# Cross attention with its small loads, context splits and projection jobs dealt out anew

## The chip, the cores and the metric

The kernel runs as one program on one core of a Trainium2 chip. The metric is the device time of one launch in microseconds (us). The core has five engines with programs of their own that meet only at semaphores: TensorE (PE in the profile; its weight loads are PEld), VectorE (DVE), ScalarE (ACT), GpSimd (POOL) and SyncE (SP, which issues most of the transfers). For this kernel a measurement tells a change from no change at about 0.3%.

## The reference, cut to what matters

Three stages run one after the other on an input x of 8 batches of 64 rows of 512: a cross attention over 1601 context rows per batch, a self-attention with relative positions, and a low-rank attention with a mixture of experts. Only the first is changed:

```python
q = split_heads(layernorm(x) @ WQ.T + WQ_b)      # 8 batches, 16 heads, 64 rows, 32 wide
k = split_heads(ctx @ WK.T + WK_b)               # 8 batches, 16 heads, 1601 rows, 32 wide
v = split_heads(ctx @ WV.T + WV_b)
scores = q @ k.T / sqrt(32)
scores = where(mask == 0, 1e-9, scores)
out = softmax(scores) @ v                        # then the output projection
```

## The kernel before, in words

**Query stage** (`query_stage`, lines 128 to 233). The queries of all batches are computed transposed into the tile qT, 128 rows (features of a chunk) by 4 chunks by 512 columns (batch and position). Each chunk is written to a scratch tensor in HBM as soon as ScalarE has added its bias (lines 169 to 171), 256 KB each. The first three quarters of batch 0's context are loaded in this stage too. The stage ends with a barrier over all engines.

**Split operands.** Every product in the cross attention is made of three f16 matmuls over a high and a low half: ScalarE writes the high half (a copy to f16), VectorE the low half (the rest). The context of a batch comes in four quarters of 402 columns through three slots of `ctx_raw`; quarter j is split by `context_high` (ACT, line 116) and `context_low` (DVE, line 124). This is step ("C", j) in the order of work, for the next batch.

**Jobs.** A K job projects one key chunk c (128 features, two head pairs) for one quarter j: 12 matmuls of 402 columns. A V job projects one tile kt of 128 context rows to values: 12 matmuls of 512 columns. A batch has 16 K jobs and 13 V jobs. Jobs write into a ring of three PSUM banks; ScalarE and then VectorE empty each bank (lines 501, 505, 582), and the job three places on waits for the second of them (line 729). Jobs marked with ' are those of the next batch.

**Pairs and iterations.** A batch has 8 pairs of heads, and one iteration (function `iteration`, line 252) serves one pair p. Its steps, which each engine takes in this one order and of which each engine does its own part, are:

- O(p-2): ACT scales and stores the pair's output (line 540)
- S(p): TensorE computes the scores, 24 half-height matmuls, two at a time (line 702); ACT copies them out (line 515)
- L(p-1): DVE writes the low half of the probabilities of the pair before, and the reciprocal of their sum (lines 582, 631, 634)
- M(p): DVE applies the mask and takes the row maximum (lines 614 to 619)
- jobs 0 and 1, with `early` steps between them
- E(p): ACT takes exponentials (line 523), then `middle` steps, then job 2
- H(p): ACT writes the high half of the probabilities (line 531), then the other jobs
- PV(p-1): TensorE multiplies the transposed probabilities of the pair before by the values, 39 matmuls of 64 columns (line 718, recorded at 675)

**Transposes.** SyncE turns each half of the probabilities by a DMA transpose (`turn`, line 438), one for the high half after H(p) and one for the low half after L(p). PV(p) waits for both. All of SyncE's transfers go out in one written order (`body`, line 451): in each iteration p first the low half of pair p-1, then the high half of pair p, then, by p, the output store (p = 1), a context quarter of the next batch (p = 0, 1, 2 and 4) and `small` and `mask` of the next batch (p = 3). `small` loads a batch's queries from scratch into both halves of the partitions of `q_raw` with four transfers of 64 KB. The mask is two transfers of 400 KB.

**Order of the work.** `batch_steps` (line 270) writes the order out by hand, with a form for the first batch, six in the middle and the last. In the middle batches iterations 0 to 7 hold these jobs: K V K V; V V V; K K K K; K K K K; V' V' V'; V' V' V'; K' K' K' V'; K' K' K' V'. The context splits are `middle` steps of iterations 3, 4 and 5 and an `early` step of iteration 6. The last batch has two K jobs in each of iterations 2 to 5 and none in 6 and 7.

Of the kernel before, what the change touches and what calls it, by code (L numbers as in the profile page):

```python
# [9 lines left out]
F32 = mybir.dt.float32  # L10
# [9 lines left out]
P = 128  # L20
# [107 lines left out]
def query_stage(nc, io, keep):  # L128


    with ExitStack() as ctx:
# [24 lines left out]
        with nc.Block() as block:  # L156

            @block.sync
            def _(sp):
# [9 lines left out]
                for c in range(NK):  # L169
                    sp.wait_ge(q_ready, c + 1)  # L170
                    sp.dma_start(io["qT"][:, c, :], qT[:, c, :]).then_inc(keep["q_out"], 16)
# [80 lines left out]
def iteration(p, jobs, early=(), middle=(), start=False):  # L252
# [6 lines left out]
            + list(middle) + list(jobs[2:3]) + [("H", p)] + list(jobs[3:]) + product)  # L259
# [10 lines left out]
def batch_steps(first, more):  # L270


    if first:
        out = (keys_of(3, 0) + [("C0", NC - 1)] + keys_of(3, 1) + [("Q0",), ("A0",)] + keys_of(0, 2, 3)
               + iteration(0, keys_of(0, 0, 1) + keys_of(1, 2) + values_of(0) + keys_of(1, 3) + values_of(1, 2, 3, 4), start=True)
               + iteration(1, values_of(5, 6, 7, 8, 9, 10, 11, 12), start=True))
    else:
        out = (iteration(0, keys_of(1, 2) + values_of(8) + keys_of(1, 3) + values_of(9))
               + iteration(1, values_of(10, 11, 12)))
    if not more:  # L280
        for p, (c, j) in enumerate(((1, 0), (2, 2), (2, 0), (3, 2)), 2):
            out += iteration(p, keys_of(c, j, j + 1))
        return out + iteration(6, []) + iteration(7, []) + [("O", NP - 2), ("L", NP - 1), ("PV", NP - 1), ("O", NP - 1)]
    out += iteration(2, keys_of(1, 0, 1) + keys_of(2, 0, 1))
    out += iteration(3, keys_of(2, 2, 3) + keys_of(3, 2, 3), middle=[("C", 0)])
    out += iteration(4, values_of(0, 1, 2, mark="'"), middle=[("C", 1)])
    out += iteration(5, values_of(3, 4, 5, mark="'"), middle=[("C", 2)])
    out += iteration(6, keys_of(0, 0, 1, 2, mark="'") + values_of(6, mark="'"), early=[("C", 3)])
    out += iteration(7, keys_of(3, 0, mark="'") + keys_of(0, 3, mark="'") + keys_of(3, 1, mark="'") + values_of(7, mark="'"),
# [38 lines left out]
def cross_attention(nc, io, keep):  # L328

    with ExitStack() as ctx:  # L330
# [90 lines left out]
        with nc.Block() as block:  # L421
# [6 lines left out]
            def _(sp):  # L428
                def small(b):
                    for odd in range(2):  # L430
                        for rows in range(2):
                            sp.dma_start(q_raw[rows * S:(rows + 1) * S, odd], io["qT"][odd * S:(odd + 1) * S, :, bass.ds(b * S, S)]).then_inc(q_in, 16)
# [18 lines left out]
                def body(a):  # L451
                    b = a.b
                    if a.first:
# [3 lines left out]
                        sp.wait_ge(keep["q_out"], 16 * NK)  # L457
# [1685 lines left out]
```

## Time and profile before

| | us |
|---|---|
| median of 3 timed runs (lowest, highest) | 1395.19 (1392.55, 1396.2) |
| the profiled execution | 1388.2 |
| its span, first to last instruction | 1386.0 |
| PE busy in the span | 1196.5 (86%) |
| DVE busy | 898.9 (65%) |
| ACT busy | 833.2 (60%) |

The cross attention takes the first 805 us of the span. A row of a timeline reads: start in us, duration in us, engine, line, operation, output<-input with its shape, how many instructions were merged, and in brackets how long the engine was idle before it and what released it. A merged PE row runs from the first start to the last end of its matmuls, and ends overlap the next start by about 0.15 us.

### The profile page before, as it was taken

How to read it: one execution, taken by the hardware profiler on the slowest of the kernel's cores; microseconds unless marked ns; L12 is line 12 of the kernel's file. 1: busy time of each engine (PE TensorE's matmuls, PEld its weight loads, DVE VectorE, ACT ScalarE, POOL GpSimd, SP SyncE). 2: the span in 40 equal slices, each digit the busy share in tenths (PEclk: the TensorE clock that was granted, in tenths of full speed). 3: DMA queues.
4: the chain of work that ended last, by engine and by line, in shares of the span. 5: the costliest groups of instructions: out<-in, count | busy, mean ns of one | idle time of the engine just before them, and what ended most of it. 6: DMA issues, size and time to landing. Idle time of an engine off the chain costs nothing. (4 is left out here: it accounts for less than half of the span.)

```text
span 1386.0 us, 26616 instructions
## 1 busy us (share of the span) xinstructions
PE 1196.5 (86%) x11338; PEld 762.7 (55%) x11338; DVE 898.9 (65%) x1365; ACT 833.2 (60%) x994; POOL 74.0 (5%) x41
## 2 busy tenths in 40 slices
PE   5898998998989989989898648977366799999995
PEld 2444554555555545545454324845244778888883
DVE  5446756666667557666575525355678899999982
ACT  3445866667667667676676614303044578888872
POOL 0000000000000000000000000021011101111110
PEclk9999999999999999999999869888687799999998
DMA  6327466576584665664854570610124599999982
GB/s 238 88 61 153 75 150 124 104 133 124 108 168 79 150 113 107 134 128 100 168 88 80 100 264 5 169 46 1 38 81 179 179 334 369 364 366 362 365 294 46
DMA packets 305845, 216.11 MB, mean 156 GB/s; under 512 B 238000, under 2 KB 264240, under 8 KB 305584
## 3 DMA queue, kind: packets, MB, share of 16 engines
q1 hardware_dynamic: 303424, 208.92, 57.2%
q0 software_dynamic: 2304, 5.51, 2.0%
q8 instruction: 89, 1.46, 0.4%
q14 instruction: 28, 0.23, 0.1%
HBM read 148.34 MB, written 12.58 MB: 116 GB/s over the span
## 5 line engine op out<-in xcount | busy, mean ns | idle before, releaser
L675 PE MATMUL x_ring<-wv_s,ctx_s 128*128 128x512 f16 (+1 forms) x1248 | 279.9, 381 | 0.0
L675 PE MATMUL x_ring<-ctx_s,wk_s 128*128 128x402 f16 x1536 | 270.6, 334 | 3.8 <-DVE ctx_s L124 2.3
L1623 DVE SCALAR_TENSOR_TENSOR e_w<-e_raw,e_w 128x2048 f16<-128x2048 f32 x90 | 204.2, 2286 | 27.7 <-ACT e_w L1619 27.7
L675 PEld LDWEIGHTS x_ring<-ctx_s,wk_s 128*128 128x128 f16 x1536 | 146.9, 98 | 125.0 <-issue 16.8
L675 PEld LDWEIGHTS x_ring<-wv_s,ctx_s 128*128 128x128 f16 (+1 forms) x1248 | 122.1, 99 | 148.4 <-issue 9.1
L1619 ACT ACTIVATE e_w<-e_raw 128x2048 f16<-128x2048 f32 x90 | 169.5, 1902 | 0.0
L1831 PE MATMUL e_ps<-e_outT,e_w 128*128 128x128 f16 x2880 | 165.6, 220 | 2.6 <-DVE e_w L1623 1.4
L1831 PEld LDWEIGHTS e_ps<-e_outT,e_w 128*128 128x128 f16 x2880 | 163.5, 99 | 3.3 <-DVE e_w L1623 1.6
L675 PE MATMUL x_ps_o<-x_v,x_probT 128*128 128x64 f16 (+1 forms) x2496 | 91.3, 199 | 63.0 <-issue 38.8
L582 DVE SCALAR_TENSOR_TENSOR x_v<-x_ring,x_v 128x512 f16<-128x512 f32 (+1 forms) x104 | 71.5, 688 | 101.0 <-ACT x_v L505 101.0
L675 PEld LDWEIGHTS x_ps_o<-x_v,x_probT 128*128 128x128 f16 (+1 forms) x2496 | 87.2, 102 | 82.2 <-issue 59.3
L582 DVE SCALAR_TENSOR_TENSOR x_prob_s<-x_prob,x_prob_s 128x1601 f16<-128x1601 f32 x64 | 116.6, 1823 | 21.6 <-ACT x_prob_s L531 21.6
L505 ACT ACTIVATE x_v<-x_ring 128x512 f16<-128x512 f32 (+1 forms) x104 | 61.8, 595 | 108.7 <-PE x_ring L675 108.7
L515 ACT ACTIVATE x_prob<-x_ps_s,x_shift 128x1608 f32<-128x1608 f32 x64 | 102.5, 1602 | 36.0 <-PE x_ps_s L702 35.6
L615 DVE CUSTOM_DVE_ANT_0 x_prob<-x_prob,x_mask 128x1601 f32<-128x1601 f32 x64 | 117.0, 1828 | 0.0
L523 ACT ACTIVATE x_prob<-x_prob,x_negmax 128x1601 f32<-128x1601 f32 x64 | 103.9, 1623 | 5.2 <-DVE x_negmax L619 4.5
L531 ACT ACTIVATE x_prob_s<-x_prob 128x1601 f16<-128x1601 f32 x64 | 98.2, 1535 | 0.2
L124 DVE TENSOR_TENSOR ctx_s<-ctx_raw,ctx_s 128x1608 f16<-128x1608 f32 x32 | 58.5, 1831 | 53.6 <-ACT ctx_s L116 53.6
L1831 PE MATMUL e_ps<-e_w,e_gT 128*128 128x512 f16 x360 | 83.3, 389 | 7.1 <-issue 3.8
L702 PE MATMUL x_ps_s<-x_kT_late,x_q_s 64*128 64x402 f16 x384 | 83.6, 354 | 0.0
L540 ACT ACTIVATE x_out_b<-x_ps_o,x_rtotal 64x32 f32<-64x32 f32 x128 | 36.1, 282 | 55.1 <-PE x_ps_o L675 53.5
L702 PE MATMUL x_ps_s<-qT,x_q_s 64*128 64x402 f16 x288 | 62.8, 354 | 0.0
(257 smaller groups left out, 1305.2 us busy)
## 6 DMA issues: line engine op xcount, KB each, us to landing
e_raw<-in_w SPq DMA_DIRECT2D x90, 1024.0 KB, 7.4
ctx_raw<-in_ctxT SPq DMA_DIRECT2D x32, 804.0 KB, 5.8
x_mask_raw<-in_mask SPq DMA_DIRECT2D x16, 400.2 KB, 5.2
x_q_raw<-scratch_qT SPq DMA_DIRECT2D x32, 64.0 KB, 3.0
x_probT<-x_prob_s SPq DMA_TRANSPOSE x128, 4.0
scratch_q_rel<-p_x SPq DMA_DIRECT2D x8, 256.0 KB, 3.8
scratch_q_rel<-p_attnT SPq DMA_DIRECT2D x8, 256.0 KB, 3.9
q_rel<-scratch_q_rel SPq DMA_DIRECT2D x4, 512.0 KB, 6.9
```

The source lines that it names most:

```text
L124: ins.tensor_tensor(ctx_s[:, 1, :, cols], keep["ctx_raw"][:, j % CTX_SLOTS], ctx_s[:, 0, :, cols], ALU.subtract).then_inc(keep["ctx_ready" ...
L505: nc.scalar.activation(v[0:n, half, 0, kt, :], bank[0:n, :], ACT.Copy, scale=V_SCALE / W_SCALE).then_inc(job_hi, 1)
L515: nc.scalar.activation(prob[:, k, :].rearrange("p (c n) -> p c n", n=KC), ps_s[:, :, 0:KC], ACT.Identity, bias=shift[:]).then_inc(scores_r ...
L523: nc.scalar.activation(prob[:, k, 0:KEYS], prob[:, k, 0:KEYS], ACT.Exp, bias=negmax[:, k:k + 1], scale=SCALE / W_SCALE, accum_out=total[:, ...
L531: nc.scalar.activation(prob_s[:, k, 0, 0:KEYS], prob[:, k, 0:KEYS], ACT.Copy, scale=P_SCALE).then_inc(p_hi, 1)
L582: return nc.vector.scalar_tensor_tensor(out=out, in0=psum, scalar=scale, in1=hi, op0=op, op1=ALU.subtract)
L615: nc.vector.tensor_tensor_reduce(out=prob[:, k, 0:KEYS], in0=prob[:, k, 0:KEYS], in1=mask01[:], scale=1.0, scalar=LOWEST, op0=ALU.mult, op ...
L675: last = nc.tensor.matmul(out, a(i), b(j), start=(start and n == 0), stop=(stop and n == 2))
L702: last = nc.tensor.matmul(ps_s[:, j, 0:KC], q_s[row:row + S, i, 2 * p:2 * p + 2, :].rearrange("p h s -> p (h s)"), keys_at(c, k, j)[row:ro ...
L1619: self.nc.scalar.activation(self.part(n, 0), self.raw[:, n % RAW], ACT.Copy, scale=W_SCALE).then_inc(self.w_hi, 1)
L1623: self.nc.vector.scalar_tensor_tensor(out=self.part(n, 1), in0=self.raw[:, n % RAW], scalar=W_SCALE, in1=self.part(n, 0), op0=ALU.mult, op ...
L1831: last = nc.tensor.matmul(to, a(i), b(j), start=(start and n == 0), stop=(stop and n == 2))
```

## The change

The scratch tensor for the queries gets a second axis, and the store waits for all four chunks and then writes each half of the partitions twice, so that a batch's queries are one transfer of 128 partitions afterwards. `iteration` gets a place `late`, behind all jobs and ahead of PV. The four context splits go there, in iterations 2 to 5. One V' job more is done ahead of a batch (tiles 0 to 8 instead of 0 to 7), key job (1, 0) moves from iteration 2 to the end of iteration 1, and the other jobs follow. On SyncE the fourth context quarter moves from p = 4 to p = 3, and the loads of queries and mask from p = 3 to p = 5. The last batch has jobs K K; K K; K K; K in iterations 2 to 5, and V V K in iteration 1.

```diff
-                for c in range(NK):
-                    sp.wait_ge(q_ready, c + 1)
-                    sp.dma_start(io["qT"][:, c, :], qT[:, c, :]).then_inc(keep["q_out"], 16)
+                sp.wait_ge(q_ready, NK)
+                for odd in range(2):
+                    for rows in range(2):
+                        sp.dma_start(io["qT"][rows * S:(rows + 1) * S, odd, :, :],
+                                     qT[odd * S:(odd + 1) * S, :, :]).then_inc(keep["q_out"], 16)
...
-def iteration(p, jobs, early=(), middle=(), start=False):
+def iteration(p, jobs, early=(), middle=(), late=(), start=False):
...
-            + list(middle) + list(jobs[2:3]) + [("H", p)] + list(jobs[3:]) + product)
+            + list(middle) + list(jobs[2:3]) + [("H", p)] + list(jobs[3:]) + list(late) + product)
...
-               + iteration(0, keys_of(0, 0, 1) + keys_of(1, 2) + values_of(0) + keys_of(1, 3) + values_of(1, 2, 3, 4), start=True)
-               + iteration(1, values_of(5, 6, 7, 8, 9, 10, 11, 12), start=True))
+               + iteration(0, keys_of(0, 0, 1) + keys_of(1, 2) + values_of(0) + keys_of(1, 3) + values_of(1, 2, 3, 4, 5), start=True)
+               + iteration(1, values_of(6, 7, 8, 9, 10, 11, 12) + keys_of(1, 0), start=True))
     else:
-        out = (iteration(0, keys_of(1, 2) + values_of(8) + keys_of(1, 3) + values_of(9))
-               + iteration(1, values_of(10, 11, 12)))
+        out = (iteration(0, keys_of(1, 2) + values_of(9) + keys_of(1, 3) + values_of(10))
+               + iteration(1, values_of(11, 12) + keys_of(1, 0)))
     if not more:
-        for p, (c, j) in enumerate(((1, 0), (2, 2), (2, 0), (3, 2)), 2):
-            out += iteration(p, keys_of(c, j, j + 1))
+        out += iteration(2, keys_of(1, 1) + keys_of(2, 2)) + iteration(3, keys_of(2, 3, 0)) + iteration(4, keys_of(2, 1) + keys_of(3, 2))
+        out += iteration(5, keys_of(3, 3))
         return out + iteration(6, []) + iteration(7, []) + [("O", NP - 2), ("L", NP - 1), ("PV", NP - 1), ("O", NP - 1)]
-    out += iteration(2, keys_of(1, 0, 1) + keys_of(2, 0, 1))
-    out += iteration(3, keys_of(2, 2, 3) + keys_of(3, 2, 3), middle=[("C", 0)])
-    out += iteration(4, values_of(0, 1, 2, mark="'"), middle=[("C", 1)])
-    out += iteration(5, values_of(3, 4, 5, mark="'"), middle=[("C", 2)])
-    out += iteration(6, keys_of(0, 0, 1, 2, mark="'") + values_of(6, mark="'"), early=[("C", 3)])
-    out += iteration(7, keys_of(3, 0, mark="'") + keys_of(0, 3, mark="'") + keys_of(3, 1, mark="'") + values_of(7, mark="'"),
+    out += iteration(2, keys_of(1, 1) + keys_of(2, 0, 1, 2), late=[("C", 0)])
+    out += iteration(3, keys_of(2, 3) + keys_of(3, 2, 3) + values_of(0, mark="'"), late=[("C", 1)])
+    out += iteration(4, values_of(1, 2, 3, mark="'"), late=[("C", 2)])
+    out += iteration(5, values_of(4, 5, 6, mark="'"), late=[("C", 3)])
+    out += iteration(6, keys_of(0, 0, 1, 2, mark="'") + values_of(7, mark="'"))
+    out += iteration(7, keys_of(3, 0, mark="'") + keys_of(0, 3, mark="'") + keys_of(3, 1, mark="'") + values_of(8, mark="'"),
                      early=[("Q",)], middle=[("A",)])
...
                 def small(b):
-                    for odd in range(2):
-                        for rows in range(2):
-                            sp.dma_start(q_raw[rows * S:(rows + 1) * S, odd], io["qT"][odd * S:(odd + 1) * S, :, bass.ds(b * S, S)]).then_inc(q_in, 16)
+                    sp.dma_start(q_raw[:], io["qT"][:, :, :, b * S:(b + 1) * S]).then_inc(q_in, 16)
...
                         if p == SLOTS and a.more:
+                            sp.wait_ge(ctx_ready[0], b + 2)
+                            load_context(sp, io, keep, b + 1, NC - 1, 0)
+                        if p == 4 and not a.first:
+                            sp.wait_ge(out_stored, 16 * b)
+                            sp.sem_inc(out_free, 1)
+                        if p == 5 and a.more:
                             sp.wait_ge(q_ready, b + 1)
                             small(b + 1)
                             sp.wait_ge(mask_ready, b + 1)
                             mask(b + 1)
-                        if p == 4:
-                            if not a.first:
-                                sp.wait_ge(out_stored, 16 * b)
-                                sp.sem_inc(out_free, 1)
-                            if a.more:
-                                sp.wait_ge(ctx_ready[0], b + 2)
-                                load_context(sp, io, keep, b + 1, NC - 1, 0)
```

## Rows read from the trace of the kernel before

**Rows 1.** Who TensorE waited for, 60 to 743 us: us in total, times, longest.

```profile
PE x_ps_o L675 <- issue: 29.1, 8, 4.5
PE x_ps_o L675 <- DVE x_v L582: 9.8, 7, 1.4
```

**Rows 2.** TensorE's timeline in batch 2 (its batch starts at 270 us).

```profile
280.29 1.31 PE L675 MATMUL x_ps_o<-x_v,x_probT 128*128 128x64 f16 x39 [1.41 <-DVE x_v L582]
282.67 8.33 PE L675 MATMUL x_ring<-ctx_s,wk_s 128*128 128x402 f16 x48
...
304.66 7.94 PE L675 MATMUL x_ring<-wv_s,ctx_s 128*128 128x512 f16 x36
316.44 2.24 PE L675 MATMUL x_ps_o<-x_v,x_probT 128*128 128x64 f16 x39 [3.83 <-issue]
...
336.31 2.75 PE L675 MATMUL x_ring<-wv_s,ctx_s 128*128 128x512 f16 x12
```

**Rows 3.** SyncE's timeline in the same batch, iterations 2 and 4.

```profile
284.68 7.90 SPq L444 DMA_TRANSPOSE x_probT<-x_prob_s  x2
...
305.56 3.08 SPq L432 DMA_DIRECT2D x_q_raw<-scratch_qT  x4
...
309.97 7.14 SPq L444 DMA_TRANSPOSE x_probT<-x_prob_s  x2
```

**Rows 4.** Issue to landing of single transposes: those issued at 309.97, 284.68 and 333.30.

```profile
DMA to landing us min/median/max: 6.4/6.4/6.4
...
DMA to landing us min/median/max: 7.0/7.0/7.0
...
DMA to landing us min/median/max: 3.8/3.8/3.8
```

**Rows 5.** Stretches: length, busy of PE, PEld, DVE, ACT, POOL, granted clock, DMA.

```profile
129.00:132.40 3.40, 3.40 (x47) 2.66 (x49) 1.18 (x3) 0.57 (x2) 0.00 (x0) 0.50 1.03 176
...
687.90:691.30 3.40, 3.40 (x42) 2.08 (x38) 1.14 (x3) 0.57 (x2) 0.00 (x0) 0.50 1.01 180
371.90:375.30 3.40, 1.99 (x50) 1.62 (x51) 1.96 (x2) 2.59 (x4) 0.00 (x0) 1.00 0.04 9
```

**Rows 6.** ScalarE's timeline, iteration 5 into 6 of batch 2.

```profile
325.92 1.62 ACT L523 ACTIVATE x_prob<-x_prob,x_negmax 128x1601 f32<-128x1601 f32 x1
...
327.54 1.53 ACT L116 ACTIVATE ctx_s<-ctx_raw 128x1608 f16<-128x1608 f32 x1
...
329.45 1.54 ACT L531 ACTIVATE x_prob_s<-x_prob 128x1601 f16<-128x1601 f32 x1
```

**Rows 7.** VectorE's timeline in the same stretch.

```profile
329.10 1.83 DVE L124 TENSOR_TENSOR ctx_s<-ctx_raw,ctx_s 128x1608 f16<-128x1608 f32 x1 [2.35 <-ACT ctx_s L116]
...
331.45 1.82 DVE L582 SCALAR_TENSOR_TENSOR x_prob_s<-x_prob,x_prob_s 128x1601 f16<-128x1601 f32 x1
...
333.51 1.83 DVE L615 CUSTOM_DVE_ANT_0 x_prob<-x_prob,x_mask 128x1601 f32<-128x1601 f32 x1
...
335.45 0.62 DVE L582 SCALAR_TENSOR_TENSOR qT<-x_ring,bias_k,qT 128x402 f16<-128x402 f32 x1
```

**Rows 8.** Who TensorE waited for in the last batch, 743 to 806 us.

```profile
PE x_ps_o L675 <- DMA x_probT<-x_prob_s: 13.0, 2, 7.5
PE x_ps_o L675 <- issue: 9.7, 5, 3.4
```

**Rows 9.** TensorE's timeline at the start of the cross attention.

```profile
32.43 6.28 PE L675 MATMUL x_ring<-ctx_s,wk_s 128*128 128x402 f16 x36 [1.52 <-PEq L156]
...
45.88 0.33 PE L702 MATMUL x_ps_s<-x_kT_wrap,x_q_s 64*128 64x402 f16 x1 [2.70 <-DVE x_kT_late L582]
```

**Rows 10.** Issue to landing of the context quarter issued at 32.39 and of batch 0's mask halves (37.21, 37.86).

```profile
DMA to landing us min/median/max: 5.1/5.1/5.1
...
DMA to landing us min/median/max: 4.7/5.2/5.8
```

**Rows 11.** SyncE's timeline at the start of the cross attention.

```profile
34.57 2.60 SPq L432 DMA_DIRECT2D x_q_raw<-scratch_qT  x4
```

More of the change, by code:

```diff
@@ L456, in body @@
                             load_context(sp, io, keep, 0, j, j % SLOTS)
-                        sp.wait_ge(keep["q_out"], 16 * NK)
+                        sp.wait_ge(keep["q_out"], 64)
                         small(0)
@@ L493, in queries @@
                 def queries(b):
-                    act.wait_ge(q_in, 64 * b + 64)
+                    act.wait_ge(q_in, 16 * b + 16)
                     for h in range(4):
@@ L2134 @@
         io[name] = nc.dram_tensor("in_" + name, value.shape, mybir.dt.from_np(value.dtype), kind="ExternalInput").ap()
-    io["qT"] = nc.dram_tensor("scratch_qT", (P, NK, T), F32, kind="Internal").ap()
+    io["qT"] = nc.dram_tensor("scratch_qT", (P, 2, NK, T), F32, kind="Internal").ap()
     io["attn"] = nc.dram_tensor("scratch_attn", (B, S, D), F32, kind="Internal").ap()
```

## The prediction

> **What bounds the kernel now.** I read the page first (TensorE is busy for 86% of the span), then TensorE's waits, its timeline, and SyncE's, ScalarE's and VectorE's timelines where it stands still. Up to 743 us the cross attention is bound by TensorE, with two stalls in each batch. [Rows 1] hold both. The value evacuation takes 9.8 us in 7 waits of 1.4: PV(0) stands right behind the last V job, and waits for ScalarE and VectorE to empty it (the 1.41 in [rows 2]). The other row has 29.1 us in 8 waits. Seven of them (28.3 us) are the wait of PV(3) at the end of iteration 4, 3.83 us in [rows 2]; the eighth is a single 0.8 in iteration 2.
>
> What PV(3) waits for is seen on SyncE [rows 3]. VectorE has the low half of pair 3 ready at 306.9. SyncE is then issuing four query loads (305.56, 3.08 us) and the mask, and issues the transpose at 309.97. It lands 6.4 us later [rows 4], at 316.4, where PV starts. A transpose with nothing ahead lands in 3.8 [rows 4]. So this one is 3.1 us late in issue and 2.6 in flight, behind the mask's bytes.
>
> Each such stall also costs clock. TensorE's granted clock is 0.50 behind it, its lower level, 1.2 GHz [rows 5]. Nine stretches of about 3.4 us like the first two rows of [rows 5] follow the seven stalls (two after batches 0 and 4). PE's busy time times what is missing from the clock is 1.7 in five of them (3.40 x 0.50) and 1.3, 1.4, 1.4 and 1.0 in the four that are partly idle or partly at full clock: 13.6 us in all. The 1.41 stall leaves the clock at 1.00 (third row of [rows 5]).
>
> **What the change removes.** (1) Queries and mask leave iteration 4 and VectorE's chain there is no later: 28.3 us, and the clock's 13.6. (2) K job (1, 0) stands between V job 12 and PV(0), 2.08 us of matmuls (8.33 / 4 in [rows 2]) over a wait of 1.41: 9.8 us in batches 0 to 6. (3) The 0.8 of iteration 2 is counted below with its successor: 0.8. (4) The last batch. Its iterations 2 to 7 are bound by the chain scores, softmax, transpose, PV, with 13.0 and 9.7 us of waits [rows 8]; a K job fewer saves nothing there. Its scores of pair 2 come 2.0 us earlier (the 1.41 stall, and a K for a V job, 0.57), those of pair 3 by 1.1, since the high half of pair 1 now waits for one job more. The end follows the later of both: 1.5 us. Sum 54.0.
>
> **What it adds.** I take each iteration's scores as time 0. Scores end at 1.1, a V job is 2.65 (7.94 / 3) and a K job 2.08 [rows 2], PV is 1.25 to the next scores. So PV is wanted at 9.1 in an iteration of three V jobs, 9.5 of four K, 10.0 of three K and a V.
>
> *One V job more ahead of the last batch.* The work up to the last batch's tail holds 2.65 us more, in the part that TensorE bounds: 2.7.
>
> *Iteration 2, batches 1 to 6.* In iteration 1 the third job is now the last, and H(1) stands behind its evacuation: H(1) ends 0.85 after the scores of iteration 2 instead of 0.6 before. Behind it on SyncE stand the transpose (1.5), the store and the context quarter (0.6 each), and then the low half of pair 1, issued near 4.0. In batch 2 it is issued at 3.1 (284.68) and lands 7.0 later, behind the context quarter [rows 3, 4]; I take 6.6, between that and the 6.4 behind a mask. 4.0 + 6.6 = 10.6 against 9.5: 1.1 us in each of six batches, 6.6. The ends are nothing and 2.
>
> *The late splits, iterations 3 to 6, batches 0 to 6.* This is the largest unknown. In a 3-job iteration ScalarE and VectorE now form a loop. ScalarE from the start of E: E, job 2, H, split is 5.07 us (325.92 to 329.45 + 1.54 in [rows 6], where it is the same four in another order). VectorE then: split to low half 1.75, low half to mask 2.06 (331.45 to 333.51), mask to next E 2.06 [rows 7]. Sum 11.0 us, where the iteration has 10.3 us of TensorE work. Before, the split lay ahead of job 2, in time in which ScalarE waited for TensorE (2.35 us of idle before the low split in [rows 7]); now it comes after H, and H after job 2, which ends at 9.1.
>
> Followed from iteration to iteration: split 0 ends on ScalarE 0.8 into iteration 3, its low half 2.7, L(2) 4.6, M(3) 6.8. Job 0's bank is free at 7.4; the fourth job wants it at 7.35, a stall of 0.2. In iteration 4, L(3) ends at 4.7, and its transpose lands at 8.6 (3.8 and 0.1), before 9.1: no stall. Split 2 ends 2.2 into iteration 5, its low half 4.05, L(4) 5.9, landing 9.8 against 9.1: 0.7. In iteration 6, L(5) ends at 5.85 and M(6) at 8.1, so job 0's bank is free at 8.75, where before it was free 7.0 in (335.45 + 0.62 in [rows 7]; the V job starts at 336.31 [rows 2]). The fourth job starts at 8.8 instead of 7.3: 1.5. That moves PV(5) to 11.4. Queries (one issue, at most 1) and mask (1.25) go out at 2.3 to 4.4, the low half at 5.9; at the 6.4 of a transpose right behind a mask it lands at 12.3, at 3.8 plus part of the mask at 10.9. I take 11.4, no further stall. Sum 0.2 + 0.7 + 1.5 = 2.4 per batch, 16.8 in seven. The ends are 0 (the two engines overlap more than I string together) and 4 per batch, 28.
>
> *The start.* Before, three of four query stores are gone when the last leaves at 31.7, and the query loads start at 34.57 [rows 11]. Now all four leave after it, and each half of the partitions is written twice: 2.1 MB instead of 0.26. The barrier at the end of the stage (the 1.52 in [rows 9]) waits for their issue, 1.2 us. Batch 0's last context quarter and the query loads stand behind the bytes. The two mask halves, 64 partitions and 0.41 MB each, land at 41.9 and 43.6 (37.21 + 4.7, 37.86 + 5.8, [rows 10]), 0.41 MB in 1.7 us. At that rate the store takes 9.0 us and lands at 42.7, 8 later than before; draining half as fast again it would take 6.0. The context quarter, now 5.1 from issue to landing [rows 10], comes 4.5 to 8.5 later, and with it the last key job and the first scores, now at 45.88 [rows 9]. With a longer low clock for one job (up to 1) less 1.9 for three query issues saved [rows 11]: 7 us, between 4 and 10.
>
> The two mask halves are also where the Trainium skill has a rule against this change: SBUF — State Buffer, section "Door 1: The DMA port swizzle", has 64 partitions reach only half of the 16 ports. By its 435 GB/s for all ports the store would take 9.6 us and the start cost 8; the mask's rate here, some 240 GB/s, lies near the rule's half.
>
> The rest (256-byte pieces of the query load, the bytes of masks and contexts, the stages behind 805 us) is as before: 0.
>
> **The sum.** Removed 54.0, added 2.7 + 6.6 + 16.8 + 7.0 = 33.1, so 20.9 us less. The profiled execution of before is 1388.2 with a span of 1386.0: 1367.3 with 1365.1. The median of the runs shown is 1395.19, 0.5% above that execution, and the execution lies below the lowest of the three; by the same ratio 1374 us.
>
> **The rivals.**
>
> *The late splits cost nothing, and iteration 2 no more than before.* For it: VectorE is busy for 65% only, and in a 3-job iteration the two engines have 8 to 9 us of work for 10.3. Against it: the order is fixed, and the loop above goes through both. Saved 54.0 - 2.7 - 7.0 = 44.3, time 1351 after scaling. With half of them 1362.
>
> *The clock still falls once in each batch.* For it: iteration 5 and 6 now have stalls close together, where before there was one long one. Against it: 1.41 us alone left the clock at 1.00 [rows 5]. It costs the 13.6 again: 1388. The Trainium skill has such a case: TensorE: Matmul & The Clock Gate, section "A second HAM failure mode: psum-queue depth-cycling", says that an engine that idles briefly and often between groups of matmuls swings between both clocks. No row here shows short stalls in a row before the last batch.
>
> *Slower: the stall only moves.* PV(5) takes the place of PV(3): SyncE issues queries and mask behind H(5), which now ends later in its iteration than H(3) did, and the low half of pair 5 stands behind the mask's bytes and waits as long as that of pair 3 does. Price 28.3 + 13.6, less the 10.5 of the bank stall (7 x 1.5) that it would hide: 31.4 over the sum, 1398.7, after scaling 1406 us. It decides when the low half of pair 5 lands later than 15 us into iteration 6; by the rows it lands at 12.3 at worst, as one query issue replaces four.
>
> *No change.* All upper ends at once (6 us more in iteration 2, 11 in the late splits, 3 at the start): 1394. Or the queries' single load or the store does not do what it says; that costs in the start alone.
>
> **How the numbers follow.** The forecast has 0.55, the splits for free (or half) 0.20, the clock 0.12, no change 0.07, slower 0.06. A difference under 0.3% (1391 to 1399) can't be told from none. Faster 0.87, same 0.07, slower 0.06. The range takes the likeliest one's own 1362 to 1386, half of the free case and the clock case: 1354 to 1389.
>
> **What would show it.** No PE stall at the end of iteration 4 and none before PV(0); low clock gone between 93 and 744 us. A stall of about 1.1 before PV(1), 0.7 before PV(4), and 1.5 inside iteration 6, between the third K job and the V job, with VectorE as releaser. The period of a middle batch 93.1 before, near 89 after. First scores near 53. It is wrong if TensorE stands over 3 us in iteration 6, or if nothing stands at all in iterations 3 to 6.

## The result and the profile after

The changed kernel takes 1376.2 us (median of four runs, 1375.5 to 1378.5), the kernel before 1394.1 in the four runs beside them. The ratio is 0.987 (interval 0.985 to 0.989): 1.3% faster. The forecast was 1374, its range 1354 to 1389.

The profiled execution of after took 1378.5 with a span of 1376.5, that of before 1388.2 with 1386.0. So the two profiles differ by 9.7 us and the medians by 18. The kernel before ran 41 times more beside the experiments, and none of those runs was under 1390; the profiled one was its best. The 41 lie between 1390 and 1401, and they are shorter where TensorE's mean granted clock is higher, which lay between 0.921 and 0.928 (correlation -0.72). The changed kernel's four lie within 3 us. The profiled execution of before was therefore a lucky one, and part of the gain is not in the comparison of the two traces. One more source of scatter is in every trace here: the stages behind the cross attention are the same in all kernels, and from the last PV to the end of the span they take between 580 and 586 us.

The page of after, engine totals and the granted clock in 40 slices of the span:

```profile
PE 1193.1 (87%) x11338; PEld 757.6 (55%) x11338; DVE 900.3 (65%) x1365; ACT 833.3 (61%) x994; POOL 74.0 (5%) x41
...
PEclk9799999999999999999999779788687799999998
```

TensorE's waits, 60 to 743 us, in the form of [rows 1] (us in total, times, longest):

```profile
PE x_ps_o L675 <- issue: 15.6, 18, 1.5
PE x_ring L675 <- DVE qT L582: 8.9, 7, 1.5
...
PE x_ps_o L675 <- DMA x_probT<-x_prob_s: 0.5, 1, 0.5
```

The 29.1 us have become 15.6, in more and shorter waits: the longest was 4.5 and is 1.5. The 9.8 us before PV(0) are gone, and the 8.9 of the second row are a new wait, for a bank of the ring. The places of the waits that are left show in TensorE's timeline of batch 3, iterations 2 and 4 to 6:

```profile
387.32 1.30 PE L675 MATMUL x_ps_o<-x_v,x_probT 128*128 128x64 f16 x39 [1.50 <-issue]
...
408.54 1.30 PE L675 MATMUL x_ps_o<-x_v,x_probT 128*128 128x64 f16 x39
...
419.74 1.30 PE L675 MATMUL x_ps_o<-x_v,x_probT 128*128 128x64 f16 x39 [0.89 <-issue]
...
422.11 6.29 PE L675 MATMUL x_ring<-ctx_s,wk_s 128*128 128x402 f16 x36
...
429.65 2.76 PE L675 MATMUL x_ring<-wv_s,ctx_s 128*128 128x512 f16 x12 [1.25 <-DVE qT L582]
...
432.38 1.30 PE L675 MATMUL x_ps_o<-x_v,x_probT 128*128 128x64 f16 x39
```

These are, in order, PV(1) with a stall of 1.50, PV(3) with none (it had the 3.83 of [rows 2]), PV(4) with 0.89, three K jobs, the V job of iteration 6, which waits 1.25 for the ring's bank, and PV(5) right behind it.

Summed over the batches, from the first scores of the cross attention to the scores of pair 1 in the last batch ("the middle section" below), with what was forecast:

| us | before | after | forecast for after |
|---|---|---|---|
| middle section | 688.4 | 666.7 | 26.4 less (it is 21.7) |
| one batch, mean of batches 1 to 5 | 92.9 | 89.8 | near 89 |
| stall before PV(0) | 9.8 in 7 | 0.5 in 1 | 0 |
| stall before PV(1) | 0.8 in 1 | 7.7 in 6 | 6.6 in 6 |
| stall before PV(3) | 28.3 in 7 | 0 | 0 |
| stall before PV(4) | 0 | 6.3 in 7 | 4.9 in 7 |
| stall before PV(5) | 0 | 1.5 in 5 | 0 |
| V job of iteration 6 waits for its bank | 0 | 8.9 in 7 | 10.5 in 7 |
| fourth job of iteration 3 waits for its bank | 0 | 0 | 1.4 in 7 |
| at the granted clock of 0.50 (1.2 GHz) | 34 | 4, at its start | 30.6 less |
| first scores at | 45.9 | 59.3 | 53 |
| last batch from the scores of pair 1 to the start of its last PV | 68.6 | 67.1 | 1.5 less |

### The profile page after: what moved, and what is told of

Same layout as the page of the kernel before. It is cut to its first block and busy times, and to the rows that moved or that the text cites. A ratio compares the mean times of both kernels' runs of the same rounds, so it can differ in the third digit from the quotient of the medians.

```text
span 1376.5 us, 26599 instructions
## 1 busy us (share of the span) xinstructions
PE 1193.1 (87%) x11338; PEld 757.6 (55%) x11338; DVE 900.3 (65%) x1365; ACT 833.3 (61%) x994; POOL 74.0 (5%) x41
## 5 line engine op out<-in xcount | busy, mean ns | idle before, releaser
L675 PE MATMUL x_ring<-ctx_s,wk_s 128*128 128x402 f16 x1536 | 276.4, 338 | 11.1 <-PEq L156 7.0
L675 PE MATMUL x_ps_o<-x_v,x_probT 128*128 128x64 f16 (+1 forms) x2496 | 86.1, 195 | 41.4 <-issue 28.4
L675 PEld LDWEIGHTS x_ps_o<-x_v,x_probT 128*128 128x128 f16 (+1 forms) x2496 | 82.4, 99 | 61.2 <-issue 53.8
L515 ACT ACTIVATE x_prob<-x_ps_s,x_shift 128x1608 f32<-128x1608 f32 x64 | 102.5, 1602 | 22.2 <-PE x_ps_s L702 21.4
L702 PE MATMUL x_ps_s<-x_kT_late,x_q_s 64*128 64x402 f16 x384 | 78.3, 337 | 0.0
L582 DVE SCALAR_TENSOR_TENSOR x_kT_late<-x_ring,bias_k,x_kT_late 128x402 f16<-128x402 f32 x64 | 40.2, 632 | 43.1 <-ACT x_kT_late L501 43.1
L1831 PEld LDWEIGHTS e_ps<-e_w,e_gT 128*128 128x128 f16 x360 | 35.0, 100 | 49.4 <-issue 9.9
```

The costliest lines, as they stand in the source:

```text
L515: nc.scalar.activation(prob[:, k, :].rearrange("p (c n) -> p c n", n=KC), ps_s[:, :, 0:KC], ACT.Identity, bias=shift[:]).then_inc(scores_r ...
L582: return nc.vector.scalar_tensor_tensor(out=out, in0=psum, scalar=scale, in1=hi, op0=op, op1=ALU.subtract)
L675: last = nc.tensor.matmul(out, a(i), b(j), start=(start and n == 0), stop=(stop and n == 2))
L702: last = nc.tensor.matmul(ps_s[:, j, 0:KC], q_s[row:row + S, i, 2 * p:2 * p + 2, :].rearrange("p h s -> p (h s)"), keys_at(c, k, j)[row:ro ...
L1831: last = nc.tensor.matmul(to, a(i), b(j), start=(start and n == 0), stop=(stop and n == 2))
```

## The experiments

The theory after the result: the stalls left are of two kinds. Those before PV(1), PV(4) and PV(5) come from the order on SyncE and from the late splits, the bank stall from the ACT-VectorE loop of the late splits alone, and the start is lost to the store and not to the reading of it. The rivals: the splits are free, or moving the loads away from iteration 4 was the whole gain. The first four kernels each undo or move one part of the changed kernel. The others edit the kernel before, take several edits together, or repeat the changed kernel. All ran beside the kernel before, and ratios are to it. The kernels ran on different chips, so two of them are compared by their ratios, or by stretches of their traces.

### e1_compact: the store written once, each chunk when it is ready

```diff
-                sp.wait_ge(q_ready, NK)
-                for odd in range(2):
-                    for rows in range(2):
-                        sp.dma_start(io["qT"][rows * S:(rows + 1) * S, odd, :, :], qT[odd * S:(odd + 1) * S, :, :])...
+                for c in range(NK):
+                    sp.wait_ge(q_ready, c + 1)
+                    for odd in range(2):
+                        sp.dma_start(io["qT"][:, odd, c, :], qT[odd * S:(odd + 1) * S, c, :])...
...
-                    sp.dma_start(q_raw[:], io["qT"][:, :, :, b * S:(b + 1) * S])...
+                    for rows in range(2):
+                        sp.dma_start(q_raw[rows * S:(rows + 1) * S], io["qT"][:, :, :, b * S:(b + 1) * S])...
```

> The changed kernel, with another way to store and load the queries: each chunk is stored as soon as it is ready (two transfers of 128 KB, once, not twice), and a batch's queries are two loads of 64 partitions instead of one of 128. Theory (the loss at the start, first scores at 59.3 us instead of 45.9, comes from the 2.1 MB that leave behind the last chunk and hold SyncE and the barrier): first scores back near 47, 9 to 12 us less in all, about 1366 against 1376.2; TensorE's stalls in the middle batches as in the changed kernel, 1.4 before PV(1), 0.9 before PV(4), 1.25 inside iteration 6. Rival (the start came later by chance of the clock, and the store costs nothing): 1373 to 1376. Rival (two load issues instead of one delay the low transpose of pair 5): 0.6 us more per batch before PV(5), 4 us of the gain lost.

Measured: 1372.1 us, ratio 0.983 (0.981 to 0.985); the changed kernel has 0.987. TensorE's waits (49 to 733 us), the start of the cross attention on TensorE, and the store on SyncE:

```profile
PE x_ps_o L675 <- issue: 18.3, 20, 1.6
PE x_ring L675 <- DVE qT L582: 8.9, 7, 1.3
...
33.48 6.28 PE L675 MATMUL x_ring<-ctx_s,wk_s 128*128 128x402 f16 x36 [2.53 <-PEq L156]
...
21.40 11.39 SPq L173 DMA_DIRECT2D scratch_qT<-qT  x8
```

The first scores come at 48.1 instead of 59.3. Up to 2.7 us of these 11.2 belong to chance (below), the rest to the store: e4 and e9, where this chance is the same and only the store and its loads differ, have the first scores at 60.1 and 49.9. The whole kernel gained 4 us in the median (0.4% by the ratios), not the 9 to 12 expected. The second rival had this in part: the second load issue is not free, and the stalls before PV(5) went from 1.5 to 4.7. Another 2.6 us lie behind the last PV, where nothing was edited.

### e2_old_queries: store and loads of the kernel before, at the new place

The store of four chunks and the four loads of 64 KB stand again as before the change; everything else, the place p = 5 of the loads too, is as after.

> The changed kernel with the query store and the four query loads of the kernel before, the loads still in iteration 5. Theory (what the single load buys is the time of SyncE ahead of the low transpose of pair 5): the start gains 9 to 12 us; the four issues of 3.1 us instead of 1.0 put the low transpose of pair 5 at 6.7 to 7.3 into iteration 6 instead of 5.85, landing near 13 instead of 11.6, so PV(5) stands 1.2 to 1.8 us longer in seven batches, 8 to 13 us: together 1374 to 1380, no change against the changed kernel's 1376.2. Rival (SyncE is free for long enough there): start alone, 1366.

Measured: 1382.1 us, ratio 0.990 (0.987 to 0.993), 2 us above what was expected at most. First scores at 45.8, as before. The stall before PV(5) is 12.7 us in 7 (1.5 in after), and TensorE's clock was at 0.50 for 6.8 us of the middle section: 3.4 right behind the first scores, as in before, and 3.4 behind the longest of the seven stalls, 2.6 us. So the single load earns some 11 us of stall, and this is why it nearly pays for what its store costs at the start: by their ratios this kernel and the changed one are 0.3% apart, near the bound of what can be told.

### e3_middle: the splits back ahead of job 2

```diff
-    out += iteration(2, keys_of(1, 1) + keys_of(2, 0, 1, 2), late=[("C", 0)])
+    out += iteration(2, keys_of(1, 1) + keys_of(2, 0, 1, 2), middle=[("C", 0)])
```

and the same for the splits in iterations 3, 4 and 5.

> The changed kernel with the four context splits as middle steps (behind the exponentials, ahead of the third job) of iterations 2 to 5, not late. Theory (the late place strings E, job, H, split, low split, L, M into a loop of 11.0 us, which causes 0.9 us before PV(4) and 1.25 us inside iteration 6): both stalls gone, 14 to 15 us less, 1361; the stall before PV(1) stays at 1.4. Rival (the splits cost the same anywhere, as VectorE has to do L and M behind them): 1376. Rival (a middle split delays H and with it the high transposes): stalls appear before other PVs, over 1376.

Measured: 1391.0 us, ratio 0.997 (0.995 to 0.999). That is a miss by 30 us. Both stalls that the late splits cause are gone: nothing before PV(4) and none in front of the V job. In their place PV(5) waits 21.4 us in 7, and the clock is at 0.50 for 23.9 us. TensorE's waits (61 to 740 us), and iteration 6 of batch 1 on SyncE and on TensorE, with the time from issue to landing of the low transpose, which goes out at 248.75:

```profile
PE x_ps_o L675 <- issue: 29.8, 16, 3.3
...
244.43 1.47 SPq L445 DMA_TRANSPOSE x_probT<-x_prob_s  x1
245.94 1.00 SPq L433 DMA_DIRECT2D x_q_raw<-scratch_qT  x1
246.99 1.32 SPq L437 DMA_DIRECT2D x_mask_raw<-in_mask  x2
248.75 8.33 SPq L445 DMA_TRANSPOSE x_probT<-x_prob_s  x3
...
249.74 2.75 PE L675 MATMUL x_ring<-wv_s,ctx_s 128*128 128x512 f16 x12
...
255.56 1.30 PE L675 MATMUL x_ps_o<-x_v,x_probT 128*128 128x64 f16 x39 [3.08 <-issue]
...
DMA to landing us min/median/max: 6.7/6.7/6.7
```

and the same stretch of the changed kernel, batch 3, on SyncE:

```profile
423.30 1.00 SPq L433 DMA_DIRECT2D x_q_raw<-scratch_qT  x1
424.35 1.32 SPq L437 DMA_DIRECT2D x_mask_raw<-in_mask  x2
426.81 1.55 SPq L445 DMA_TRANSPOSE x_probT<-x_prob_s  x1
...
DMA to landing us min/median/max: 5.5/5.5/5.5
```

The times that follow are counted from the scores of iteration 6. In e3 the high half of pair 5 is only ready at 1.95 (ScalarE writes it after the split), in the changed kernel at 0.8 (the split comes behind it). Queries and mask stand behind its transpose and go out 1.15 us later. The low transpose itself goes out at about the same time in both (5.8 in the changed kernel; 5.9 in e3, 6.3 in the batch shown), as it waits for VectorE in the one, and in e3 mostly for SyncE to issue the mask. But in e3 more of the mask's bytes are still in flight in front of it: it lands between 12.6 and 13.2 in the seven batches, in the changed kernel between 11.2 and 12.0. This is about half of the 3.1 us. The other half is TensorE's own: without the bank stall it reaches PV(5) at 10.0, with it at 11.3. This is the rival "the stall only moves to PV(5)", and in e3 it holds for 21.4 of the 28.3 us. What keeps it away in the changed kernel are the late splits, whose cost was the forecast's largest term.

### e4_between: the loads ahead of the high half's transpose

On SyncE the high half of pair p is issued behind the store and the loads of its iteration instead of in front of them. It is wanted a whole iteration later; the low half of the pair before, wanted at once, no longer has the loads right in front of it.

```diff
                         if p or not a.first:
                             turn(a, p - 1, 1)
-                        turn(a, p, 0)
...
                             mask(b + 1)
+                        turn(a, p, 0)
```

> The changed kernel with every load of SyncE (output store, context quarters, queries, mask) moved ahead of the high transpose of its iteration, so behind the low transpose of the pair before, where SyncE waits for H anyway; nothing else. Theory (PV(1)'s 1.4 us in batches 1 to 6 and PV(5)'s 0.2 to 0.4 come from the low transpose that stands behind those loads in issue and in flight): both gone, 7.7 + 1.5 + 0.5 = 9 to 10 us less, 1366 to 1367; low transposes land in 3.8 everywhere. Rival (they then wait for VectorE's L instead): less than 3 us.

Measured: 1366.4 us, ratio 0.979 (0.978 to 0.981), as expected. TensorE's waits (61 to 732 us):

```profile
PE x_ring L675 <- DVE qT L582: 8.4, 7, 1.3
PE x_ps_o L675 <- issue: 8.3, 8, 1.6
```

The stalls before PV(1) and PV(5) are gone. What is left is 6.7 us before PV(4) and the 8.4 of the bank, both from the late splits, and 1.6 in the last batch. One moved line is worth 10 us here, as the loads now go out while SyncE would stand waiting for the high half.

### e5_before_between and e6_before_p5: one part on the kernel before

e5 moves turn(a, p, 0) in the kernel before as e4 does, with the loads of queries and mask still at p = 3, and the fourth context quarter still behind it. e6 changes one line of the kernel before:

```diff
-                        if p == SLOTS and a.more:
+                        if p == 5 and a.more:
```

> The kernel before with one edit in SyncE's order: output store, context quarters 0 to 2, queries and mask go out ahead of the high transpose of their iteration instead of behind it. Jobs, splits and query store as before. Theory (PV(3)'s stall is the low transpose behind four query loads and a mask, in issue and in flight, and the low clock behind it comes from that stall): both gone, 28.3 + 13.6 + 0.8 us less, about 1352 against 1394, less than the whole change reaches (1376); the 1.4 before PV(0) stays. Rival (VectorE's early split is what makes the low half late): PV(3) still stands 2 us or more, 1375 or more.

> The kernel before with queries (four loads) and mask moved from iteration 3 to iteration 5 of SyncE, behind the high transpose there, and nothing else. Theory (the move alone moves the stall: H(5) ends 1.95 into iteration 6 when its split stands ahead of it, then transpose, queries and mask, low transpose at 7.9, landing near 14.5 against 10.0): 4 to 4.5 us before PV(5) in seven batches, low clock behind it, 1392 to 1400. Rival (iteration 6 has room): 1352.

Measured: e5 1363.0 us, ratio 0.976 (0.974 to 0.979); e6 1397.3, ratio 1.000 (0.998 to 1.002). The waits of e5 (47 to 720 us):

```profile
PE x_ps_o L675 <- DVE x_v L582: 11.3, 8, 1.4
PE x_ps_o L675 <- issue: 9.3, 7, 2.0
PE x_ring L675 <- DVE ctx_s L124: 5.8, 7, 0.8
```

and of e6 (47 to 754 us), with PV(5) of one batch:

```profile
PE x_ps_o L675 <- issue: 31.8, 16, 3.8
...
340.18 1.34 PE L675 MATMUL x_ps_o<-x_v,x_probT 128*128 128x64 f16 x39 [3.45 <-issue]
```

e5 removes the stall of PV(3) and the low clock with it, from the kernel before, with no other edit, and is faster than the changed kernel. It came 11 us above its expectation, and it has 15.1 us of stalls in iteration 5 that before did not show behind the 3.83 of iteration 4: 9.3 us before PV(4) and 5.8 us of a V job that waits for VectorE's split. e6 shows the move of the loads by itself: the stall goes from PV(3) to PV(5) (21.9 us in 7, the longest 3.8, where 4 to 4.5 each were expected), the clock is at 0.50 for 27.3 us, the same two new stalls appear in iteration 5, and nothing is gained. So the move of the loads away from iteration 4 was not the whole gain; alone it is none.

### e7_all and e9_between_compact: the parts together

e7 has the edits of e1, e3 and e4, e9 those of e1 and e4.

> The changed kernel with the three edits together: splits in the middle of iterations 2 to 5, SyncE's loads ahead of the high transposes, queries stored by chunk and loaded in two. Theory (with the loads ahead, a late H(5) no longer has queries and mask between itself and the low transpose, so the middle splits now save what the late ones cost): no PE stall over 0.3 us between 93 us and the last batch, no low clock there, a middle batch of 85.9 us instead of 89.8; from 1366.4 (loads ahead alone) 15 for the stalls and 6 to 9 for the start, about 1344. Rival (middle splits cost in themselves): the stall of 3 us before PV(5) stays, 1370 or more.

> As e7_all, but with the splits late, as in the changed kernel: loads ahead of the high transposes, queries stored by chunk and loaded in two. It closes the square of late and middle splits with loads ahead and behind. Theory (with loads ahead, the late place costs its loop: 0.95 us before PV(4) and 1.2 us inside iteration 6, 15.1 us in seven batches): 1339.7 + 15 = 1355, a middle batch of 87.6 to 88.1 us. Rival (the gain of e7_all over the other runs was the start alone): 1341.

Measured: e7 1339.7 us, ratio 0.958 (0.956 to 0.961); e9 1356.7, ratio 0.972 (0.970 to 0.974). Both as expected within 5 us. e7 is the best version of this case, 2.9% under the changed kernel by the ratios; its middle batches take 85.3 us. Its page, and TensorE's waits from 49 to 700 us:

```profile
PE 1189.3 (89%) x11338; PEld 760.9 (57%) x11338; DVE 898.3 (67%) x1365; ACT 829.6 (62%) x994; POOL 74.0 (6%) x41
...
PE x_ps_s L702 <- DVE x_kT_late L582: 2.0, 1, 2.0
PE x_ps_o L675 <- issue: 0.5, 1, 0.5
```

The 2.0 are the wait for the first scores. Behind them TensorE stands for 0.5 us in the 637 of the middle section. With e3 and e4 the ratios make a square, but its lower right cell has the other store too, and the changed kernel came out at 0.987 once and at 0.991 once (e10). The length of the middle section is the cleaner measure, as the store lies ahead of it: it is 654.6 us in e4 as in e9. The rows of e3 and e9 (columns as in [rows 5]; those of after and e7 stand further down):

```profile
60.20:739.40 679.20, 648.60 (x5484) 355.97 (x5484) 427.58 (x677) 465.16 (x613) 0.00 (x0) 0.98 0.60 118
```

```profile
49.85:704.50 654.65, 638.77 (x5486) 350.82 (x5488) 428.05 (x677) 467.14 (x613) 0.00 (x0) 1.00 0.63 121
```

| ratio; middle section in us | loads behind the high half | loads ahead of it |
|---|---|---|
| late splits | 0.987 and 0.991 (changed); 666.7 | 0.979 (e4), with e1's store 0.972 (e9); 654.6 |
| splits ahead of job 2 | 0.997 (e3); 679.2 | with e1's store 0.958 (e7); 637.3 |

With the loads behind, the late splits make the middle section 12.5 us shorter; with the loads ahead they make it 17.3 us longer. They make up for the order on SyncE, and where that is mended they only cost.

### e8_before_k_last: key job (1, 0) at the end of iteration 1, alone

```diff
-        out = (... + iteration(1, values_of(10, 11, 12)))
+        out = (... + iteration(1, values_of(10, 11, 12) + keys_of(1, 0)))
...
-    out += iteration(2, keys_of(1, 0, 1) + keys_of(2, 0, 1))
+    out += iteration(2, keys_of(1, 1) + keys_of(2, 0, 1))
```

with the same in the first and the last batch, on the kernel before.

> The kernel before with key job (1, 0) moved from the start of iteration 2 to the end of iteration 1, and nothing else. Theory (a job between the last V job and PV(0) covers its evacuation): the 1.4 before PV(0) gone in eight batches, 11 us; iteration 2 is one job shorter, so PV(1) is wanted 2.1 us sooner while its low transpose lands only 1 us sooner: 1.0 us more there in six batches. Together 5 to 6 us less, 1388. Rival (PV(1) takes back all of it): 1394.

Measured: 1395.9 us, ratio 0.999 (0.997 to 1.001). TensorE's waits (49 to 740 us):

```profile
PE x_ps_o L676 <- issue: 39.3, 15, 5.0
```

The 9.8 us before PV(0) are gone, and 10.0 us in 6 stand before PV(1), where 0.8 was. PV(1) takes all of it back, as its low half is on SyncE behind the output store and the context quarter, and lands, counted from the start of its batch, within 0.6 us of when it did. So the rival holds, and the 5 to 6 us expected did not come. Two of the six stalls, 2.1 and 2.3 us, also had a stretch at 0.50 behind them, which before did not have there.

### e10_changed_again: the changed kernel beside the last ones

> The changed kernel itself, on the same chip as e9_between_compact. Theory: 1374 to 1378, a ratio of 0.986 to 0.989 to before; its executions within 4 us of each other, where those of before spread over 8 and more, since its stalls no longer reach the clock. First scores at 56.5 or at 59, by whether the clock rises before or during the query product.

Measured: 1382.9 us (1380 to 1385), ratio 0.991 (0.988 to 0.993). That is a miss: 5 us above the expectation, the runs 4.8 us apart and those of before 5.7, and the first scores at 60.4. The middle batches are those of the first time (89.7 us each, last PV at 792.1 where it was 793.1), so the steps stand. The profiled execution is only 2.6 us longer than the first one, and these lie behind the last PV (586.2 us to the end instead of 583.4). The medians are 6.7 us apart, and the runs had a granted clock of 0.928 to 0.931 over all where the first four had 0.931 to 0.933. Why there was less clock was not found. By both measurements the change is worth 0.9 to 1.3%.

## Why the forecast was right, and where it was not

**The stalls removed.** PV(3) and PV(0) went as said, 28.3 and 9.3 of 9.8 us. The cause named for PV(3), loads ahead of the low half on SyncE, is shown by e5, which edits nothing but the place of the loads in SyncE's order. The reason for PV(0) is shown by e8, but so is that it would be worth nothing alone.

**The clock.** The low clock between 93 and 744 us is gone, so the rival in which it still falls once a batch was wrong: stalls of 0.2 to 1.5 us, two to five in a batch, left the clock at 1.00 in after. In e3, with stalls of 2.6 to 3.3 before PV(5), 0.50 was back in six of seven batches; the 3.08 shown above is the one that had no low clock behind it. What this gave back is smaller in the traces than the 13.6 forecast. TensorE's busy time and clock over the middle section of before, after and e7 (columns as in [rows 5]):

```profile
45.90:734.30 688.40, 649.42 (x5474) 357.00 (x5476) 427.00 (x676) 467.20 (x612) 0.00 (x0) 0.98 0.60 116
```

```profile
59.30:726.00 666.70, 641.65 (x5484) 350.72 (x5484) 428.48 (x677) 467.91 (x613) 0.00 (x0) 1.00 0.60 120
```

```profile
48.70:686.00 637.30, 636.78 (x5484) 352.85 (x5484) 426.69 (x677) 464.49 (x613) 0.00 (x0) 1.00 0.63 124
```

Busy time fell by 7.8, and with the V job that was added (2.65) by 10.4. In e7, which has the same matmuls as after, it fell by 15.3. So the 13.6 of clock are there, and after has 4.9 us of busy time that e7 has not. It has 25 stalls more than e7, 0.2 us for each; e4 and e9, with 14 more, have 1.9 us more busy time, though e7 has 3.4 us at 0.50 and they have none. What in a stall it is was not settled. This is 3 of the 5 us by which the middle section fell short of the forecast; the rest is PV(1) (1.1) and a single stall before PV(0) (0.5).

**PV(1).** Forecast 1.1 in six batches, measured 0.7 to 1.5, mean 1.3. The order on SyncE is as the forecast had it, in batch 3:

```profile
377.42 1.47 SPq L445 DMA_TRANSPOSE x_probT<-x_prob_s  x1
378.93 1.01 SPq L450 DMA_DIRECT2D scratch_attn<-x_out_b  x1
379.99 0.59 SPq L108 DMA_DIRECT2D ctx_raw<-in_ctxT  x1
380.62 6.76 SPq L445 DMA_TRANSPOSE x_probT<-x_prob_s  x2
```

High half, store, context quarter, then the low half at 380.62, without a break: SyncE is the chain here. The store's issue was taken at 0.6 and took 1.0, which is the size of the miss in this batch.

**The late splits.** Forecast 16.8 us (0.2 + 0.7 + 1.5 per batch), measured 16.7 in other shares: nothing in iteration 3, 0.90 before PV(4), 1.25 at the bank of iteration 6 and 0.2 before PV(5) (which e4 does not have, so it is of SyncE's order too). The middle sections of e9 and e7, which differ in the splits alone, are 17.3 us apart. The loop of ScalarE and VectorE is what sets it, in the same batch on ScalarE and VectorE:

```profile
418.11 1.63 ACT L523 ACTIVATE x_prob<-x_prob,x_negmax 128x1601 f32<-128x1601 f32 x1 [1.21 <-DVE x_negmax L619]
...
420.21 1.53 ACT L531 ACTIVATE x_prob_s<-x_prob 128x1601 f16<-128x1601 f32 x1
421.64 1.53 ACT L116 ACTIVATE ctx_s<-ctx_raw 128x1608 f16<-128x1608 f32 x1
...
423.20 1.83 DVE L124 TENSOR_TENSOR ctx_s<-ctx_raw,ctx_s 128x1608 f16<-128x1608 f32 x1 [2.17 <-ACT ctx_s L116]
424.95 1.82 DVE L582 SCALAR_TENSOR_TENSOR x_prob_s<-x_prob,x_prob_s 128x1601 f16<-128x1601 f32 x1
427.02 1.83 DVE L615 CUSTOM_DVE_ANT_0 x_prob<-x_prob,x_mask 128x1601 f32<-128x1601 f32 x1
428.96 1.17 DVE L582 SCALAR_TENSOR_TENSOR qT<-x_ring,bias_k,qT 128x402 f16<-128x402 f32 x2
```

ScalarE waits 1.21 for VectorE and VectorE 2.17 for ScalarE, though both are busy for two thirds of the time. The low half of pair 5 (424.95) is behind the split (423.20), and the emptying of the bank (428.96) behind the mask. That is 8.0 into the iteration, and the V job starts at 8.7 as forecast (8.8). The rival "the splits cost nothing" is refuted by this and by e7 against e9. What the forecast did not see is the other sign of the late splits: they bring the high half of pair 5 forward by 1.15 us, and with it the loads, and so PV(5) waits less. It gave the slower rival 0.06, on the landing of the low half of pair 5 against 15 us. That landing was at 11.2 to 12.0, near the 11.4 it took, and at most 13.2 in e3. But 15 us was the mark for the full price alone: in e3, where TensorE would be at PV(5) at 10.0, a landing at 13 was enough for 21.4 us of stalls and 23.9 us at 0.50, about three quarters of the 28.3 us, and nearly all of the clock's 13.6, that the forecast set for this rival.

**The start** is the step that was mis-sized: 7 us forecast (4 to 10), 13.4 measured. SyncE and TensorE there:

```profile
34.41 5.56 SPq L173 DMA_DIRECT2D scratch_qT<-qT  x4
...
40.62 1.70 SPq L108 DMA_DIRECT2D ctx_raw<-in_ctxT  x1
...
46.23 0.60 SPq L433 DMA_DIRECT2D x_q_raw<-scratch_qT  x1
...
40.67 8.87 PE L675 MATMUL x_ring<-ctx_s,wk_s 128*128 128x402 f16 x36 [7.01 <-PEq L156]
...
53.66 4.20 PE L675 MATMUL x_ring<-ctx_s,wk_s 128*128 128x402 f16 x12 [4.12 <-DVE ctx_s L124]
```

The four store issues take 0.55, 0.59, 1.90 and 2.40 us, where the four stores of before took 0.32 to 0.35 each. The barrier waits for them: TensorE stands 7.01 us where it stood 1.52 [rows 9], while 1.2 was taken for their issue. This is the term that was mis-sized. Behind them the context quarter is issued 8.2 us later (40.62 for 32.39), and behind the store's bytes it takes 9.6 us to land instead of 5.1, so it lands 12.7 later, at 50.17; the forecast had 4.5 to 8.5. From its landing to the first scores it is 9.1 us, 0.7 more than before. The three K jobs that took 6.28 take 8.87, at the granted clock of 0.50 to which it had fallen in the wait, but they end before the quarter lands.

Up to 2.7 us of the 13.4 are not of the change: the query product ended at 33.7 in the profile of after and at 30.9 in that of before, because the full clock was granted at 22 us and not at 15.5. Of the other profiles, e1, e2, e5 and e6 had the early grant (30.95 to 31.2) and e3, e4, e7, e8, e9 and e10 the late one (33.1 to 33.7), whatever their store. With the old store the late grant put the first scores at 48.3 (e8), 2.4 later than the early one (45.8 to 46.2). With the changed store all four profiles had the late one, and first scores at 59.3 to 60.4. Like against like the change therefore cost 11 to 12 us at the start, just above the forecast's upper end of 10. The four parts of the store land at 38.7, 41.3, 43.7 and 46.2, 0.52 MB in 2.5 us each. That is near 210 KB a microsecond, somewhat below the 240 the forecast took from the mask halves. In the same trace the first three context quarters, loads of 0.82 MB into 128 partitions, land 2.2 and 2.1 us apart, 380 KB a microsecond. The Trainium skill's rule (SBUF — State Buffer, "Door 1: The DMA port swizzle") of half the ports for 64 partitions agrees with these rates, though no run here stored the same bytes from 128 partitions.

**The last batch** came out as forecast, 1.5 us shorter (68.6 to 67.1 us up to its last PV).

**Profile and median.** The sum for the profiled execution was 1367.3, and it came out at 1378.5, 11 us too high: 5 us from the middle section and 6 from the start, of which 2 to 3 by chance. The median came out 2 us from the forecast because the profiled execution of before was a lucky one: the gain in the medians is 18 us rather than 10. The forecast put 7 us on top of its sum, as the median of before lies 0.5% above its profiled execution, but the median of after lies 2 us below its own, so this step was wrong by 9 us in the other direction. That the forecast hit the time so closely is luck: errors of 11 and of 9 us cancelled.

The kernels with a long stall in each batch scatter widely (before 1390 to 1401, e6 1389 to 1400, e8 1390 to 1402, e3 1385 to 1397), most of the others little (e4 1366.1 to 1366.9, e9 1356.1 to 1357.3, e7 1336 to 1341). The second group has 4 or 5 runs each, the first 10 or more, and e2 spreads over 9 us with stalls of 1.5 to 2.6, so the link between stalls and scatter is likely but not shown.

## What to carry to other kernels

On a queue that issues in one written order, put bulk loads where the queue waits anyway, ahead of the transfer that is wanted late and behind the one that is wanted now; the one moved line of e4 and e5 was worth 10 and 34 us, the moved key job by itself (e8) nothing. No run has the whole redistribution of the jobs alone. A stall hides those behind it, so before a stall is counted as a gain, follow the next iteration without it (e5 lost 15 us of its 43 there, e8 all of its 10). When an edit is costed, look at what it brings forward as well: the late splits were costed at 17 us, and with the loads behind the high half they made the middle section 12.5 us shorter.

## What the runs showed of the hardware

- A DMA's issue is no constant. SyncE's four issues of 0.52 MB took 0.55, 0.59, 1.90 and 2.40 us while the ones before them were still in flight. The barrier at the end of the stage waited for these issues and not for the landings: the last issue ended at 39.97, TensorE started at 40.67 after 7.01 us of standing, and the last part landed at 46.2.
- From 70 us to the last batch, a granted clock of 0.50 followed the long stall (2.6 to 5.0 us) in every batch of before, e6 and e8 and in six of seven of e3 (not behind 3.08). It also followed a stall of 2.6 in e2 and stalls of 2.1 and 2.3 in e8. It followed none of 1.8 or less, such as six stalls before PV(5) in e2, of 1.5 to 1.8, or the two to five in each 90 us of after. The Trainium skill has short and frequent idling as a danger too (TensorE: Matmul & The Clock Gate, "A second HAM failure mode: psum-queue depth-cycling"); no run here showed it.
- TensorE's first matmul starts at 12.6 to 13.0 us in all twelve profiles, and up to there the programs are the same. The full clock was granted at 15.5 to 17.0 us in five of them and at 21.0 to 22.2 in seven, and with the late grant the query product ended 2 to 3 us later.
